# Feed-forward of a Perceiver block: FP8-style rounding moved between engines, cut into finer slices, with another way to the tensor-wide maximum

### Which function is being tuned?

```python
def _fp8_matmul(x2d, w):
    scale_x = jnp.maximum(jnp.max(jnp.abs(x2d)) / FP8_MAX, 1e-06)
    scale_w = jnp.maximum(jnp.max(jnp.abs(w)) / FP8_MAX, 1e-06)
    x8 = (x2d / scale_x).astype(jnp.float8_e4m3fn)
    w8 = (w / scale_w).astype(jnp.float8_e4m3fn)
    out = jnp.matmul(x8.astype(x2d.dtype), w8.astype(x2d.dtype).T)
    return out * (scale_x * scale_w)
...
x2d = x.reshape(-1, shape[-1])              # 512 x 1024
h = _fp8_matmul(x2d, w_fc)                  # 512 x 4096
h = jnp.square(jax.nn.relu(h))
out = _fp8_matmul(h, w_proj)                # 512 x 1024
...
x = x + _L0_xattn_ref(_layernorm(x, axis=-1), ctx_512, ...)
x = x + _L0_attn_ref(_layernorm(x, axis=-1), L0_attn_w_qkv, L0_attn_w_o)
x = x + _L0_ffn_ref(_layernorm(x, axis=-1), L0_ffn_w_fc, L0_ffn_w_proj)
```

### What was edited?

Input and hidden tensor are both rounded by ScalarE (two scaled copies) and VectorE (mask, then two fused clamp-and-add or clamp-and-subtract passes); GpSimd has no work left in this stage. The input goes in slices of one tile of 128 x 512, from a copy `xt` of the turned tiles that ScalarE makes; the hidden tensor in two slices of one tile and then of two. For the input, the eight first hidden tiles are summed side by side. The maximum over the partitions is a TensorE transpose of the per-partition maximum, broadcast to 128 columns, and a VectorE reduction of the result. The maximum of each hidden tile is taken from the bank, before the scaling and relu. The output rows are stored in two halves.

```diff
--- before.py
+++ after.py
@@ -1608,23 +1608,27 @@
         row_max, all_max = several(2, "row_max", [P, 1]), several(2, "all_max", [P, 1])
         scale, inv, inv_grid, joint = [several(2, n, [P, 1]) for n in ("scale", "inv", "inv_grid", "joint")]
 
-        scaled, lift = several(DT // 2, "scaled", [P, 2, T]), several(DT // 2, "lift", [P, 2, T])
+        xt = sb("xt", [P, DT, T])
+        scaled, lift = several(2, "scaled", [P, 2, T]), several(2, "lift", [P, 2, T])
         x8 = sb("x8", [P, DT, T], BF16)
         w8 = several(NS, "w8", [P, D], BF16)
         relu = several(2, "relu", [P, T])
-        relu_max = sb("relu_max", [P, FT])
+        tile_max = sb("tile_max", [P, FT])
         h = sb("h", [P, FT, T])
         h8 = several(2, "h8", [P, 2, T], BF16)
         y = xn
 
-        step = mem.sem("ml_step")
-        reduced, turned = mem.sem("ml_reduced"), mem.sem("ml_turned")
+        turned, xt_ready, spread = mem.sem("ml_turned"), mem.sem("ml_xt"), mem.sem("ml_spread")
         scaled_ready, masked, sum_ready = [mem.sem(f"ml_{n}") for n in ("scaled", "masked", "sum")]
-        rounded, w_in, fc_summed = mem.sem("ml_rounded"), [mem.sem(f"ml_w_in{u}") for u in range(NS)], mem.sem("ml_fc")
-        relu_ready, relu_seen, h_ready = mem.sem("ml_relu"), mem.sem("ml_relu_seen"), mem.sem("ml_h")
+        x8_ready, h8_ready = mem.sem("ml_x8"), mem.sem("ml_h8")
+        w_in, fc_summed = [mem.sem(f"ml_w_in{u}") for u in range(NS)], mem.sem("ml_fc")
+        relu_ready, h_ready = mem.sem("ml_relu"), mem.sem("ml_h")
         proj_done, row_done = mem.sem("ml_proj"), mem.sem("ml_row_done")
         y_ready, stored = mem.sem("ml_y"), mem.sem("ml_stored")
         scales = [mem.sem(f"ml_scales{i}") for i in range(2)]
+
+        def halves(tiles, c):
+            return tiles[c // 2 % 2][:, c % 2, :]
 
         with nc.Block() as block:
             @block.sync
@@ -1644,70 +1648,47 @@
                         sp.wait_ge(proj_done, NS * j + u - NS + 1)
                         load(FT + NS * j + u, u)
                 for t in range(B):
-                    sp.wait_ge(y_ready, 2 * t + 2)
-                    sp.dma_start(out_dram[t, :, :], y[:, t, :]).then_inc(stored, 16)
-                sp.wait_ge(stored, 16 * B)
-
-            @block.gpsimd
-            def _(pool):
-                for i in range(2):
-                    pool.wait_ge(scales[i], 1)
-                    pool.partition_all_reduce(all_max[i][:, :], row_max[i][:, :], P, bass.bass_isa.ReduceOp.max)\
-                        .then_inc(reduced, 1)
-                    if i == 0:
-                        for k in range(DT // 2 - 1):
-                            pool.wait_ge(sum_ready, k + 1)
-                            pool.tensor_tensor(x8[:, 2 * k:2 * k + 2, :], lift[k][:, :, :], scaled[k][:, :, :],
-                                               ALU.subtract).then_inc(rounded, 1)
-
-                def hidden(k, v, first):
-                    pool.wait_ge(sum_ready, DT // 2 + k + 1)
-                    if not first:
-                        pool.wait_ge(proj_done, 2 * k - 2)
-                    pool.tensor_tensor(h8[v][:, :, :], lift[v][:, :, :], scaled[v][:, :, :], ALU.subtract)\
-                        .then_inc(rounded, 1)
-
-                hidden(1, 1, True)
-                with pool.Fori(1, FT // 4) as j:
-                    for v in range(2):
-                        hidden(2 * j + v, v, False)
+                    for n in range(2):
+                        cols = slice(n * W, (n + 1) * W)
+                        sp.wait_ge(y_ready, 2 * t + n + 1)
+                        sp.dma_start(out_dram[t, :, cols], y[:, t, cols]).then_inc(stored, 16)
+                sp.wait_ge(stored, 16 * 2 * B)
 
             @block.tensor
             def _(pe):
+                def spread_max(i):
+
+                    pe.wait_ge(scales[i], 1)
+                    if i == 0:
+                        pe.wait_ge(xt_ready, 1)
+                    pe.transpose(mem.bank[0][:, 0:P], row_max[i][:, 0:1].broadcast_to([P, P]), mem.ident[:, :])\
+                      .then_inc(spread, 1)
+
                 for c in range(DT):
                     for b in range(B):
                         mm = pe.transpose(mem.bank[c][:, b * S:(b + 1) * S], xn[:, b, c * P:(c + 1) * P],
                                           mem.ident[:, :])
                     mm.then_inc(turned, 1)
-
-                def fc(t, j, u, first):
-                    pe.wait_ge(w_in[u], 16 * j + 16)
-                    if first:
-                        pe.wait_ge(rounded, DT // 2)
-                    else:
-                        pe.wait_ge(relu_ready, t - NS + 1)
-                    for c in range(DT):
-                        mm = pe.matmul(mem.bank[u][:, :], w8[u][:, c * P:(c + 1) * P], x8[:, c, :],
-                                       start=(c == 0), stop=(c == DT - 1))
-                    mm.then_inc(fc_summed, 1)
-
-
-                for u in range(4):
+                spread_max(0)
+
+                for u in range(NS):
                     pe.wait_ge(w_in[u], 16)
                 for c in range(DT):
-
-                    pe.wait_ge(rounded, max(2, c // 2 + 1))
-                    for u in range(4):
+                    pe.wait_ge(x8_ready, c + 1)
+                    for u in range(NS):
                         mm = pe.matmul(mem.bank[u][:, :], w8[u][:, c * P:(c + 1) * P], x8[:, c, :],
                                        start=(c == 0), stop=(c == DT - 1))
                         if c == DT - 1:
                             mm.then_inc(fc_summed, 1)
-                for u in range(4, NS):
-                    fc(u, 0, u, True)
                 with pe.Fori(1, NG) as j:
                     for u in range(NS):
-                        fc(NS * j + u, j, u, False)
-                pe.wait_ge(relu_ready, FT)
+                        pe.wait_ge(w_in[u], 16 * j + 16)
+                        pe.wait_ge(relu_ready, NS * j + u - NS + 1)
+                        for c in range(DT):
+                            mm = pe.matmul(mem.bank[u][:, :], w8[u][:, c * P:(c + 1) * P], x8[:, c, :],
+                                           start=(c == 0), stop=(c == DT - 1))
+                        mm.then_inc(fc_summed, 1)
+                spread_max(1)
 
                 def proj(u, rows, first, last):
                     for b in rows:
@@ -1720,7 +1701,11 @@
 
                     for u in range(n):
                         pe.wait_ge(w_in[u], 16 * NG + 16 * j + 16)
-                        pe.wait_ge(rounded, DT // 2 + NS // 2 * j + u // 2 + 1)
+                        if first and u == 0:
+                            pe.wait_ge(relu_ready, FT)
+                            pe.wait_ge(h8_ready, 1)
+                        else:
+                            pe.wait_ge(h8_ready, NS * j + 2 * (u // 2) + 2)
                         proj(u, range(B), first and u == 0, False).then_inc(proj_done, 1)
 
                 group(0, True, NS)
@@ -1730,7 +1715,7 @@
 
                 for u in range(NS - 4, NS):
                     pe.wait_ge(w_in[u], 16 * 2 * NG)
-                pe.wait_ge(rounded, DT // 2 + FT // 2)
+                pe.wait_ge(h8_ready, FT)
                 for b in range(B):
                     for u in range(NS - 4, NS):
                         mm = proj(u, (b,), False, u == NS - 1)
@@ -1738,15 +1723,21 @@
 
             @block.scalar
             def _(act):
-                act.wait_ge(scales[0], 4)
-                for k in range(DT // 2):
-                    for i in range(2):
-                        act.wait_ge(turned, 2 * k + i + 1)
-                        act.activation(lift[k][:, i, :], mem.bank[2 * k + i][:, :], ACT.Copy, scale=inv_grid[0][:, 0:1])\
-                           .then_inc(scaled_ready, 1)
-                    for i in range(2):
-                        act.activation(scaled[k][:, i, :], mem.bank[2 * k + i][:, :], ACT.Copy, scale=inv[0][:, 0:1])\
-                           .then_inc(scaled_ready, 1)
+                for c in range(DT):
+                    act.wait_ge(turned, c + 1)
+                    act.copy(xt[:, c, :], mem.bank[c][:, :]).then_inc(xt_ready, 1)
+
+                def twice(i, lifted, out, source):
+                    act.activation(lifted, source, ACT.Copy, scale=inv_grid[i][:, 0:1]).then_inc(scaled_ready, 1)
+                    act.activation(out, source, ACT.Copy, scale=inv[i][:, 0:1]).then_inc(scaled_ready, 1)
+
+                act.wait_ge(scales[0], 5)
+                for c in range(DT):
+                    if c >= 4:
+                        act.wait_ge(x8_ready, c - 3)
+                    act.wait_ge(xt_ready, c + 1)
+                    twice(0, halves(lift, c), halves(scaled, c), xt[:, c, :])
+
                 with act.Fori(0, FT // 2) as j:
                     for u in range(2):
                         t = 2 * j + u
@@ -1754,87 +1745,82 @@
```

(111 more changed lines are left out.)

### What did one profiled run look like?

How to read it: one execution, slowest core, us unless ns; L and a number is a source line. 1 busy time by engine, 2 the same in 40 slices (tenths; PEclk the granted TensorE clock), 3 DMA queues, 4 the chain that set the end, 5 groups by cost and what they waited for, 6 DMA issues and landing times. The chain is left out here.

```text
span 1782.6 us, 27369 instructions
## 1 busy us (share of the span) xinstructions
PE 1645.4 (92%) x9461; PEld 1371.4 (77%) x9472; DVE 1125.5 (63%) x1571; ACT 777.3 (44%) x1576; POOL 408.1 (23%) x202
## 2 busy tenths in 40 slices
PE   4998999998999989999899998998999999985976
PEld 4986999987989878998799884777888887773432
DVE  5326666665666687676776750457766675458897
ACT  1224444443444555666565552336555564222300
POOL 3303500026000180000200001444343442431044
PEclk9999999999999999999999999999999999996998
DMA  7433222213222131111111103343545443212532
GB/s 299 160 110 108 93 71 71 90 58 112 82 82 71 47 112 59 53 65 53 42 64 60 53 30 123 101 165 101 181 142 194 159 170 112 83 59 89 147 95 94
DMA packets 58020, 180.91 MB, mean 101 GB/s; under 512 B 6400, under 2 KB 7552, under 8 KB 57216
## 3 DMA queue, kind: packets, MB, share of 16 engines
q1 hardware_dynamic: 57984, 180.45, 29.8%
HBM read 161.55 MB, written 18.87 MB: 101 GB/s over the span
## 5 line engine op out<-in xcount | busy, mean ns | idle before, releaser
L66 PE MATMUL bank<-xa_kn,xa_pt_hi 128*128 128x256 f32 x1024 | 294.1, 287 | 14.4 <-DVE xa_pt_lo L854 13.5
L67 PE MATMUL bank<-xa_kn,xa_pt_hi 128*128 128x256 f32 x1024 | 292.7, 286 | 0.0
L68 PE MATMUL bank<-xa_kn,xa_pt_lo 128*128 128x256 f32 x1024 | 292.5, 286 | 0.0
L854 DVE TENSOR_TENSOR xa_pt_lo<-bank,xa_pt_hi 128x512 fp32r<-128x512 f32 x256 | 170.7, 688 | 132.5 <-ACT xa_pt_hi L749 132.5
L66 PE MATMUL bank<-xa_kt_hi,xa_qs_hi 128*128 128x512 f32 x512 | 219.6, 429 | 7.1 <-DVE xa_kt_lo L840 3.6
L794 ACT ACTIVATE xa_probs<-bank,xa_neg_max 128x512 f32<-128x512 f32 x256 | 172.6, 687 | 119.6 <-DVE xa_neg_max L868 119.6
L749 ACT CAST xa_pt_hi<-bank 128x512 fp32r<-128x512 f32 x256 | 143.9, 588 | 175.6 <-PE bank L662 175.6
L849 DVE TENSOR_REDUCE xa_cmax<-bank 128x1 f32<-128x512 f32 x256 | 176.2, 690 | 68.4 <-PE bank L68 55.6
L66 PEld LDWEIGHTS bank<-xa_kn,xa_pt_hi 128*128 128x128 f32 x1024 | 199.3, 195 | 19.3 <-DVE xa_pt_lo L854 9.6
L68 PE MATMUL bank<-xa_kt_hi,xa_qs_lo 128*128 128x512 f32 x512 | 203.1, 397 | 0.0
L67 PE MATMUL bank<-xa_kt_lo,xa_qs_hi 128*128 128x512 f32 x512 | 202.1, 395 | 0.0
(11 more groups left out here) (158 smaller groups left out, 3075.6 us busy)
## 6 DMA issues: line engine op xcount, KB each, us to landing
xa_w_tile<-in_ffn SPq DMA_DIRECT2D x96, 512.0 KB, 3.3
sa_w<-in_wqkv SPq DMA_DIRECT2D x48, 512.0 KB, 5.1
sa_f_raw<-in_ffn SPq DMA_DIRECT2D x32, 512.0 KB, 4.1
ml_w<-ffn SPq DMA_DIRECT2D x64, 256.0 KB, 2.7
qp_wlat<-in_wlat SPq DMA_DIRECT2D x16, 576.0 KB, 5.1
qp_wq<-in_wq SPq DMA_DIRECT2D x16, 512.0 KB, 4.3
rope_kv<-in_ctx SPq DMA_DIRECT2D x4, 2048.0 KB, 8.0
ffn<-xa_rounded SPq DMA_DIRECT2D x32, 256.0 KB, 2.0
```

Of the source, the lines that this page charges most:

```text
L66: pe.matmul(out, w_hi, m_hi, start=first, stop=False)
L67: pe.matmul(out, w_hi, m_lo, start=False, stop=False)
L68: return pe.matmul(out, w_lo, m_hi, start=False, stop=last)
L854: dve.tensor_tensor(pt_lo[:, rows, :], t_bank[c % 2][:, :].rearrange("p (t s) -> p t s", s=S), pt_hi[:, rows, :].bitcast(F32), ALU.subtrac ...
```

### How fast was the old version?

| | |
|---|---|
| time, median of 3 runs | 1766.38 us (1765.61 to 1774.5) |
| profiled execution, own time | 1784.43 us |
| its span | 1782.6 us |
| PE busy over the span | 1645.4 us (92%) |
| DVE / ACT / POOL busy over the span | 1125.5 / 777.3 / 408.1 us |
| feed-forward in the span | from about 1611 us to the end |
| 1700 to 1720 us: PE / DVE / POOL busy of 20 us | 16.79 / 19.69 / 11.81 us |
| 1660 to 1680 us: PE / DVE / ACT busy of 20 us | 19.95 / 16.96 / 7.56 us |

### What was predicted before the run?

The prediction took VectorE as the second matrix's limit before the change and TensorE, barely, after it. Savings of 18 us there and 8.5 us in the first matrix summed to 26.5 us, giving 1740 us, range 1730 to 1753.

### Faster or slower?

Faster: a run takes 1.6% less time than it did.

| | before | after |
|---|---|---|
| time, median of 4 runs | 1770.44 us (1765.61 to 1777.8) | 1743.65 us (1741.61 to 1745.71) |
| ratio after / before | | 0.984, 95% interval 0.981 to 0.987 |
| span of the profiled execution | 1782.6 us | 1739.3 us |

The change saved 26.8 us by the medians. The two profiled spans differ by 43.3 us, but the feed-forward begins at 1611.2 us in one and at 1595.1 us in the other: 16 us of the difference lie ahead of the changed code. So all that follows counts inside the feed-forward, between marks that every trace has: the start of the reduction of the normalized input, the start of the pass that writes the first `inv_grid`, the same for the second, the start of the last pair of output passes, the end.

The account below looks back on a forecast made before the run.

Parts of the forecast that it names:

- GpSimd's absence brings the mask down to 0.69 us throughout: Second matrix: VectorE's mask pass, 2.46 us on average with GpSimd working, takes 0.69 us throughout once GpSimd is idle.
- TensorE becomes the limit, barely, at 3.5 us a pair; 2 us for hand-overs: Second matrix: TensorE's 16 matmuls take 3.5 us a pair against VectorE's 3.25; hand-overs add 2 us over the stretch.
- 67 us for the second matrix, 3 more should the clock fall in the last wait: Second scale to last matmul: about 67 us, 18 saved; a clock fall before the last four tiles returns 3 us.
- the likeliest case of the clock: Second matrix, last wait: a renewed clock fall was only a possibility, costing 3 us, outside the 67 us.
- Other terms: Second matrix: 2.5 us to the first rounded tile, 12 half-rate matmuls (5 us), 4 to 6 us last wait.
- In the first matrix TensorE starts about 10 us earlier; eight tiles end near 19 us after the scale; 8 to 9 us saved: First matrix: TensorE starts near 1621, eight tiles finish near 1638; late banks cost 1.5 us; 8 to 9 us saved.
- The two maxima cancel within 1 us: Maxima of input and hidden tensor: their changes in time cancel within 1 us.
- The way to the other side: Both matrices: pass waits over 2 us a pair, persistent half-rate clock, about 1778 us; slower was given 0.02.
- The sum, 26.5 us: Whole feed-forward: 18 us from the second matrix plus 8.5 from the first, 26.5 us saved, giving 1740 us.

### Why was the prediction right?

The main cause of the measured gain is that GpSimd no longer works beside VectorE in the second matrix. In the traces the feed-forward became 27.2 us shorter: 16.9 in the second matrix, 7.8 in the first, 1.9 in the input and its scale, 0.5 at the end. In the kernel before, a GpSimd subtraction of 2.7 us ran beside nearly each pair, and VectorE's mask, started 0.5 us into it, took 2.46 us on average. With GpSimd's subtractions given to VectorE and nothing else changed, the same mask took 0.69 us, the second matrix 75.1 us in place of 85.5, and the feed-forward became 13.5 us shorter, half of the whole gain. With a GpSimd instruction that nobody waits for added beside each pair of the changed kernel, the second matrix went from 68.6 back to 83.5 us. The four values side by side:

| second matrix, us | passes and slices of the kernel before | passes and slices of the changed kernel |
|---|---|---|
| GpSimd at work | 85.5 (before) | 83.5 |
| GpSimd idle | 75.1 (VectorE subtracts too) | 68.6 (after) |

The rest of the change (copies on ScalarE, fused clamps, a first slice of one tile) is worth 2.0 us while GpSimd works and 6.5 us once it is idle. Of these 6.5, 1.3 are the earlier first slice: TensorE starts 3.2 us after the second scale in place of 4.5; what the copies alone are worth was not run. The left and the right column are not the same step: on the left VectorE pays for GpSimd's absence with a pass of 1.22 us on each pair, so 10.4 us is the net worth of GpSimd's absence and 14.9 us, on the right, what it is worth without that price. In that column GpSimd's instruction also reads another tile than the subtraction of before, so that cell is near, not equal, to what a partial change would give.

Point by point:

- **"GpSimd's absence brings the mask down to 0.69 us throughout": right.** Measured 0.694 us on average. The Trainium skill, page "SBUF — State Buffer", section "🔬 SBUF: two separate sides", says that a VectorE instruction in a two-port mode, or one with two inputs in SBUF against a GpSimd instruction that reads SBUF, shares a pair of ports with GpSimd by an exclusive lock, and that the one that comes later waits for the whole of the other's instruction. The trace agrees in order: in the timeline of the kernel before, below, the mask starts inside GpSimd's instruction (1718.89 to 1721.58) and ends 0.55 us behind it, at 1722.13, while the first pass, begun ahead of GpSimd, keeps its 0.75 us (ends on GpSimd are rough, so 0.55 may stand for the mask's own 0.69). So does the run with a GpSimd instruction added beside each pair: the mask that started 0.34 us ahead of it kept its 0.69 us, and the pass with two inputs that started inside it took 2.71 in place of 1.23, ending 1.08 us behind it. The runs show the order and the cost; that it is this lock and no other contention stands on the Trainium skill alone.
```profile
1718.63 0.75 DVE L1819 TENSOR_SCALAR ml_lift<-ml_h,ml_inv_grid 128x1024 f32 x1
1719.41 2.72 DVE L1822 TENSOR_SCALAR ml_lift<-ml_lift 128x1024 uint32<-128x1024 uint32 x1
1722.16 1.28 DVE L1825 SCALAR_TENSOR_TENSOR ml_scaled<-ml_h,ml_inv,ml_lift 128x1024 f32<-128x1024 f32 x1
1723.36 0.75 DVE L1819 TENSOR_SCALAR ml_lift<-ml_h,ml_inv_grid 128x1024 f32 x1
...
1718.89 2.69 POOL L1667 TENSOR_TENSOR ml_h<-ml_lift,ml_scaled 128x1024 bf16<-128x1024 f32 x1 [2.04 <-PE bank L1715]
```

- **"TensorE becomes the limit, barely, at 3.5 us a pair; 2 us for hand-overs": the pair time is nearly right.** It is 3.61 us, in a loop through both engines, since two buffers tie VectorE's next pair to TensorE's last but one. VectorE alone could do 3.28 (seen with four buffers) and TensorE 3.49 (63 matmuls in 13.76 us in the first matrix, so 0.218 for each of 16). Over 14 pairs that is 14 x 0.12 = 1.7 us, which the 2 us covered.
- **"67 us for the second matrix, 3 more should the clock fall in the last wait": it was 68.6.** The step that erred is the likeliest case of the clock: before the last four tiles TensorE was idle for 3.65 us, and in all five kernels with this wait (3.65 to 5.50 us) the first 7 to 12 matmuls behind it ran at half rate, granted clock 0.50. It should have been counted as the expected case, at 1.5 to 2.6 us. With four buffers for the rounded pairs the wait was 0.70 us, the clock stayed at 1.00, and 7.5 us were won in all: 2.95 by the wait, 2.6 by the clock and the rest by the pairs. Other terms missed both ways: 3.2 us to the first matmul, not 2.5; 7 matmuls at half rate behind it, not 12 (about 1 us less); 3.65 us in the last wait, not 4 to 6. The terms as written add up to 66.5 to 68.5 us, so that part of the near hit is errors that cancel.
- **"In the first matrix TensorE starts about 10 us earlier; eight tiles end near 19 us after the scale; 8 to 9 us saved": the gain was 7.8 us, about 6.7 at an equal clock.** TensorE started 3.4 us after the scale, where 12.8 had passed before, so 9.4 us earlier; the forecast had 2 us, but the first slice needs both ScalarE copies before VectorE's two fused passes. The eight tiles were done 18.9 us after the scale, 19.7 in the two runs with the lower clock. The restart cost 1.8 us, near the 1.5 foreseen, but in part for another reason: the ninth tile waited 1.47 us for its weights, whose buffer also comes free only near the end of all eight, and not for a bank; the tenth waited 0.34 us for its bank. With four hidden tiles summed first in place of eight, the first matrix was 1.3 to 1.5 us longer by the traces, so most of the gain is the early start. With GpSimd's subtractions given to VectorE and nothing else changed, the first matrix was 2.9 us shorter than before. How the rest of the early start divides between finer slices and fused passes was not run.
- **"The two maxima cancel within 1 us" (TensorE's turn in place of GpSimd's reduction, at both scales): right at an equal clock.** Input and its scale went from 7.9 to 7.2 us, and to 6.0 in the execution with the higher clock. The second maximum has two more small passes: 1.39 us from the first reduction to `inv_grid` (the factor that brings a tensor onto the grid) became 1.82. The turn by TensorE alone was not run apart from the copies, so its share stays open.
- **The way to the other side, over 2 us a pair for the waits between passes and a half-rate clock that persists, did not come.** Three passes take 0.69 + 1.23 + 1.23 = 3.15 us and VectorE alone needs 3.28; in the changed kernel a pair's passes span 3.38 us (1697.03 to 1700.41). The waits between them are 0.13 to 0.23 us a pair. The output in half rows was not run apart; the last stretch is 0.5 us shorter.

The sum, 26.5 us, met the timed 26.8 with terms that erred by 1 to 2 us each and partly cancelled. That it came within 0.3 us is luck: the interval of the ratio, 0.981 to 0.987, leaves 23 to 34 us, and of the 27.2 us in the traces about 2 come from the higher clock of one execution. What lies ahead of the feed-forward differed by 16 us between the two profiled executions and has no part in it.

### What carries over to other kernels?

A VectorE instruction that takes several times its usual duration only in some places is a sign to look at what GpSimd runs at that moment; work "offloaded" to GpSimd can cost VectorE as much as it saves: here 2.7 us of subtraction cost about 2 us of stretched mask, more than the 1.23 us that VectorE needs to do it itself. When the engine that limits a stage is relieved, look next at the buffers between it and its successor: with two of them the pair time became the loop through both engines, and four buffers were worth another 7.5 us by the traces. When several results are accumulated side by side, their weight buffers come free together as well as their banks, and the restart waits for the loads (1.47 us here).

### What was not expected of the hardware?

Which VectorE instruction was stretched went by which started inside GpSimd's: in the second matrix of the kernel before it was the one-input mask (0.69 to 2.72 us), in the run with a GpSimd instruction added beside each pair it was the two-input fused pass (1.23 to 2.71 us), while the mask, started 0.16 to 0.35 us ahead of GpSimd, kept its time. GpSimd was not spared either: its subtraction took 2.69 us beside VectorE's passes and 2.34 us the one time, at the end, when VectorE was idle. ScalarE's copies in the same stretch stayed at 1.15 us with GpSimd and without. And in the second matrix each wait of TensorE of 3.65 us or more was followed by half rate (granted clock 0.50), for 7 to 12 matmuls of 0.43 us; a wait of 1.1 to 1.2 us in each pair (the run with the GpSimd instruction added) left the granted clock at 1.00 from 1690 to 1735 us.
